# Splitting the attention output from PSUM on ScalarE and VectorE, and issuing the value products by the time left in two modelled queues

**Profile.** How to read it: one execution, slowest core, us unless ns; L and a number is a source line. 1 busy time by engine, 2 the same in 40 slices (tenths; PEclk the granted TensorE clock), 3 DMA queues, 4 the chain that set the end, 5 groups by cost and what they waited for, 6 DMA issues and landing times. The chain is left out here.

```text
span 3615.7 us, 54576 instructions
## 1 busy us (share of the span) xinstructions
PE 3524.2 (97%) x20584; PEld 2506.3 (69%) x20584; DVE 2101.8 (58%) x4033; ACT 1367.8 (38%) x2592; POOL 2093.0 (58%) x804
## 2 busy tenths in 40 slices
PE   8999999799999999999999999999986999999999
PEld 6888888455555555555555555555536999999999
DVE  4444444677777777777777777777733222222222
ACT  2111111246566656556655565566552000000000
POOL 1222211369999999999999999999980111111110
PEclk9999999789999999999999999999997999999999
DMA  4333333412202211220221122022005222222221
GB/s 149 104 101 101 109 107 92 95 36 65 59 20 65 71 34 44 65 65 13 69 67 42 37 65 65 24 60 65 19 16 161 88 70 93 70 93 70 86 76 53
DMA packets 275845, 251.86 MB, mean 70 GB/s; under 512 B 58184, under 2 KB 212296, under 8 KB 275536
## 3 DMA queue, kind: packets, MB, share of 16 engines
q1 hardware_dynamic: 267344, 248.94, 24.0%
q10 hardware_dynamic: 8320, 0.52, 0.2%
HBM read 151.88 MB, written 96.47 MB: 69 GB/s over the span
## 5 line engine op out<-in xcount | busy, mean ns | idle before, releaser
L856 POOL TENSOR_TENSOR p_probs<-p_probs 128x2048 f32<-128x2048 f32 (+3 forms) x474 | 1753.4, 3708 | 175.9 <-PE p_o L975 84.0
L1032 DVE TENSOR_REDUCE p_mx<-p_sm 128x1 f32<-128x512 f32 (+3 forms) x2240 | 1387.6, 668 | 395.6 <-PE p_sm L934 242.3
L888 ACT ACTIVATE p_probs<-p_st 128x512 f32<-128x512 f32 (+1 forms) x2240 | 1161.9, 588 | 678.0 <-PE p_sum L975 274.4
L934 PE MATMUL p_sm<-p_k_st,p_q_st 96*128 96x512 f32 x1536 | 603.1, 419 | 4.1 <-DVE p_mx L1032 1.4
L958 PE MATMUL p_st<-p_q_st,p_k_st 98*128 98x512 f32 x1536 | 602.5, 430 | 3.0 <-ACT p_probs L888 2.4
L975 PE MATMUL p_o<-p_probs,p_v_st 128*32 128x512 f32 (+3 forms) x5120 | 572.9, 537 | 0.0
L1211 POOL TENSOR_TENSOR p_res<-p_x,p_bias 128x1024 f32<-128x1024 f32 x32 | 76.7, 2397 | 748.3 <-DMA out_dram<-p_res 700.3
L958 PEld LDWEIGHTS p_st<-p_q_st,p_k_st 98*128 98x128 f32 x1536 | 284.3, 191 | 281.4 <-ACT p_probs L888 207.4
L934 PEld LDWEIGHTS p_sm<-p_k_st,p_q_st 96*128 96x128 f32 x1536 | 288.2, 192 | 153.0 <-DVE p_mx L1032 84.2
L220 POOL TENSOR_TENSOR p_rot<-p_by_cos,p_by_sin 128x1280 f32<-128x1280 f32 x32 | 94.7, 2961 | 482.2 <-DVE p_by_sin L363 482.2
L93 PE MATMUL p_qkv<-p_w_hi,p_xt_hi 128*128 128x512 f32 x768 | 309.4, 403 | 2.5 <-DVE p_xt_lo L349 2.5
(11 more groups left out here) (125 smaller groups left out, 4053.4 us busy)
## 6 DMA issues: line engine op xcount, KB each, us to landing
p_q_st<-q_halves SPq DMA_DIRECT2D x192, 256.0 KB, 4.5
p_x<-in_L_attn_hidden_states SPq DMA_DIRECT2D x64, 512.0 KB, 4.5
q_halves<-p_f_hi SPq DMA_DIRECT2D x32, 512.0 KB, 3.3
q_halves<-p_f_lo SPq DMA_DIRECT2D x32, 512.0 KB, 4.1
o_halves<-p_o_hi SPq DMA_DIRECT2D x64, 256.0 KB, 2.2
o_halves<-p_o_lo SPq DMA_DIRECT2D x64, 256.0 KB, 2.1
p_o_hi<-o_halves SPq DMA_DIRECT2D x32, 512.0 KB, 4.2
p_o_lo<-o_halves SPq DMA_DIRECT2D x32, 512.0 KB, 5.3
```

Of the source, the lines that this page charges most:

```text
L856: pool.tensor_tensor(total, total, probs[:, t % NP, :, q0:BANK], ALU.add).then_inc(add_ok, 1)
L888: act.activation(out, src, ACT.Exp, scale=SM_SCALE).then_inc(p_ok, 1)
L934: mm = pe.matmul(sm[:, at, :], queries(h0), k_st[u][0:MROW, x * BANK:(x + 1) * BANK], start=True, stop=True)
L1032: dve.tensor_reduce(out, src, AX.X, ALU.max).then_inc(piece_used, 1)
```

**Starting point.**

| what | value |
| --- | --- |
| median of three runs | 3612.61 us (3610.9 to 3614.25) |
| the profiled execution's own time | 3617.44 us |
| its span in the profile | 3615.7 us |
| TensorE busy over the span | 3524.2 us, 97% |
| GpSimd busy over the span | 2093.0 us, 58% |
| VectorE busy over the span | 2101.8 us, 58% |
| ScalarE busy over the span | 1367.8 us, 38% |
| ScalarE's copy of `o_ps` (line 894), mean of one | 596 ns |
| full-array matmuls of 512 columns in attention, from start to start | about 0.235 us |
| waits of TensorE's value products for GpSimd, 740 to 2730 us | 1.5 us |

**Task.**

```python
xn = layernorm(x)
q, k, v = rope(xn @ Wq.T), rope(xn @ Wk.T), xn @ Wv.T     # 32 query heads, 8 key/value heads of 32
attn = softmax(causal(q @ k.T / sqrt(32)))                  # 4 query heads share a key head
out = x + (attn @ v) @ Wo.T + lora_ffn(xn)                  # top 2 of 8 experts of rank 16
```

**Patch.** ScalarE rounds the high half and VectorE subtracts the low half, both from the product that VectorE now leaves in `sum_ps`; GpSimd only adds. TensorE's next row sum waits until the low half is taken. `choose` no longer counts undone banks of the two rings, but takes the time until which VectorE's and ScalarE's modelled queues hold work: values go when each engine that could be fed holds 1700 ns, and go on while none of these is dry. One modelled cost, that of a masking matmul of 128 columns, goes from 109 to 62 ns.

```diff
+    RESERVE = 1700
...
-            [("norm", *chunk_before)] if t == sums.chunk_sums[c][0] and g + c else [])
+            [("lower", *chunk_before)] if t == sums.chunk_sums[c][0] and g + c else [])
...
-    def behind(self, kind):
-
-        name, per = ("bank", N_USES) if kind == "max" else ("exp", NB)
-        ks = range(max(0, self.at[kind] - RING), self.at[kind])
-        return sum(self.done.get((name, *divmod(k, per)), self.now + 1) > self.now for k in ks)
...
-        fed = {k: self.behind(k) for k in ("max", "logits")}
-        feed = [k for k in fed if k in can]
+        feed = [k for k in ("max", "logits") if k in can]
+        dry = {k: self.free[e] + sum(x[3] for x in self.queue[e]) for k, e in (("max", "dve"), ("logits", "act"))}
         if "value" in can:
-            full = min(fed.values()) == RING
-            go_on = self.mode == "values" and all(fed[k] for k in feed)
+            full = all(dry[k] >= self.now + self.RESERVE for k in feed)
+            go_on = self.mode == "values" and all(dry[k] > self.now for k in feed)
             if full or go_on or not feed:
                 return "value"
-        return min(feed, key=lambda k: (fed[k], k == "max")) if feed else None
+        return min(feed, key=dry.get) if feed else None
...
-                end = self.run(kind, [full(wide)] * heads + ([full(x * P)] if use[0] == "part" else []))
+                end = self.run(kind, [full(wide)] * heads + ([("full", max(62, 0.453 * x * P))] if use[0] == "part" else []))
...
-                free = [("halves", *divmod(n - 2, CH))] if n > 1 else []
-                self.post("dve", ("norm", g, c), 2350, [("value", g, e), ("take", g, c)] + free)
-                self.post("pool", ("halves", g, c), 1900, [("norm", g, c)])
-                self.post("sp", ("store", g, c), 760, [("halves", g, c)])
+                self.post("dve", ("norm", g, c), 2350, [("value", g, e), ("take", g, c)])
+                self.post("act", ("upper", g, c), 600, [("norm", g, c)])
+                self.post("dve", ("lower", g, c), 690, [("upper", g, c)])
+                self.post("sp", ("store", g, c), 760, [("lower", g, c)])
...
-            def halves(g, c):
-                n = CH * g + c
-                wait_alone(pool, norm_ok, n + 1, waited)
-                wait_after_start(pool, o_out[c % 2], 32 * (CH // 2 * g + c // 2))
-                pool.tensor_copy(o_hi[:, c % 2, :], o_n[:, c % 2, :]).then_inc(oh_ok, 1)
-                pool.wait_ge(oh_ok, n + 1)
-                pool.tensor_tensor(o_lo[:, c % 2, :], o_n[:, c % 2, :], o_hi[:, c % 2, :].bitcast(F32),
-                                   ALU.subtract).then_inc(ol_ok, 1)
...
+            def upper(g, c):
+
+                n = CH * g + c
+                act.wait_ge(norm_ok, n + 1)
+                wait_after_start(act, o_out[c % 2], 32 * (CH // 2 * g + c // 2))
+                act.activation(o_hi[:, c % 2, :], sum_ps[:], ACT.Copy).then_inc(oh_ok, 1)
...
-                    wait_after_start(pe, norm_ok, CH * g + c)
+                    wait_after_start(pe, ol_ok, CH * g + c)
...
-                wait_after_start(dve, ol_ok, n - 1)
-                dve.tensor_tensor(o_n[:, c % 2, :], o_raw[:, c % 2, :], sum_ps[:], ALU.mult).then_inc(norm_ok, 1)
+                dve.tensor_tensor(sum_ps[:], o_raw[:, c % 2, :], sum_ps[:], ALU.mult).then_inc(norm_ok, 1)
+
+            def lower(g, c):
+
+                dve.wait_ge(oh_ok, CH * g + c + 1)
+                dve.tensor_tensor(o_lo[:, c % 2, :], sum_ps[:], o_hi[:, c % 2, :].bitcast(F32),
+                                  ALU.subtract).then_inc(ol_ok, 1)
```

More of the change, by code:

```diff
@@ L743, in attention @@
         recip_t = s.sb("recip_t", [P, BANK // HD], F32)
-        o_n = s.sb("o_n", [P, 2, BANK], F32)
         o_hi = s.sb("o_hi", [P, 2, BANK], F32R)
@@ L856, in add @@
                 pool.tensor_tensor(total, total, probs[:, t % NP, :, q0:BANK], ALU.add).then_inc(add_ok, 1)
[L858 to L862, removed]
+            for _, g, t in plan["pool"]:
+                add(g, t)
         @block.scalar
@@ L894, in take_o @@
                 act.activation(o_raw[:, c % 2, :], o_ps[:], ACT.Copy).then_inc(o_left, 1)
+            def upper(g, c):
[3 more added lines that the diff above has]
+                act.activation(o_hi[:, c % 2, :], sum_ps[:], ACT.Copy).then_inc(oh_ok, 1)
             for kind, g, n in plan["act"]:
-                if kind == "exp":
+                if kind == "upper":
+                    upper(g, n)
+                elif kind == "exp":
                     exponential(g, n)
@@ L1060, in _ @@
                     normalise(g, n)
+                elif kind == "lower":
+                    lower(g, n)
                 elif ORDER[n][0] == "turn":
```

**Outcome.** About level: a run takes 0.29% more time than it did.

The changed kernel takes 3624.64 us (median of 8 runs, 3622.22 to 3627.64); the kernel before, run beside it, 3614.11 us (8 runs, 3610.9 to 3616.09). The ratio is 1.0029, 95% interval 1.0019 to 1.0039: slower by 10.5 us.

A forecast was written before the change was run, and what follows sets the result against it. The prediction took TensorE to bound the attention stage, put no direct cost on the moved work, and counted one visit saved per chunk, 64 x 0.18 = 12 us. It forecast 3600 us, range 3574 to 3624.

The forecast's parts named there:

- TensorE bounds the stage, and work on the others counts only through its order.: Attention stage: TensorE busy 498.08 of 500 us; moved work is worth only what it does to TensorE's order.
- The moved halves have room on ScalarE and VectorE, and no direct cost.: Attention: 122 us leave GpSimd, VectorE gets 44, ScalarE 38; both have idle time, so no direct cost was put on the end.
- The new rule and the free GpSimd save one visit per chunk, 64 x 0.18 = 12 us.: TensorE's order in attention: fewer switches between full-array and value matmuls, one visit saved per chunk, 12 us in all.
- A visit costs 0.18 us.: TensorE in attention: entering and leaving one stretch of value matmuls costs about 0.18 us, read from one visit shown.
- The counter-case: hand-overs hold up exponentials and maxima, 0.25 us per chunk, giving 3628 us.: Attention: two new ScalarE/VectorE hand-overs make TensorE wait about 0.25 us per chunk, 3628 us; slower by over 0.2%: chance 0.24.

**Why the prediction was wrong.**

The main cause of the measured 10.5 us is the order that the new plan gives the engines, TensorE's above all. With that order and the halves back on GpSimd, the kernel took 3627.04 us against 3613.72; with the old order and the moved halves, 3621.3. TensorE's order has 558 visits (a visit is a stretch of value products, which use 32 columns of the array, between two full-array matmuls) where it had 527, and a steady group takes 125.74 us instead of 125.07: 0.51 us of it at the two ends of two more visits, 0.17 in waits for the rings of PSUM banks that ScalarE and VectorE empty.

*TensorE bounds the stage, and work on the others counts only through its order.* Right. GpSimd lost 6% of its load in the stage, and no microsecond of it came back: TensorE had waited for it 1.5 us in all.

*The moved halves have room on ScalarE and VectorE, and no direct cost.* Right in the order that was planned with them: with and without them that order took 3624.64 and 3627.04 us, which the intervals don't tell apart. In the old order, with the halves put in at its modelled times, they cost 7.6 us, in waits. Their cost in the changed kernel is indirect, through the order, as the next step shows.

*The new rule and the free GpSimd save one visit per chunk, 64 x 0.18 = 12 us.* This step failed, by its sign first. Attention has 31 visits more, not 64 fewer. The new rule of `choose` alone did save visits, 9 of them, but its order let the rings run low, and the kernel took 3648.65 us; the moved halves alone added 15 visits, and it took 3642.3; the whole change adds 31. The plan, which fixes the order when the program is built, tells why each visit ended: ends because a row sum waited for GpSimd fell from 60 to 31, ends because a value step waited for an exponential rose from 367 to 415. It is tempting to conclude that an early GpSimd splits the visits, because value steps no longer collect behind a late row sum. The plans speak against that as the main cause. With the new rule alone, and the halves still on GpSimd, the first count falls too, to 34, and there are fewer visits. The old plan, with halves that take no modelled time on any engine, has only 16 such ends, and still 527 visits. The changed plan, with its halves taking no modelled time on ScalarE and VectorE, has 528 visits instead of 558: 10 more than the rule's own 518 with GpSimd free, and 30 more again with the 600 and 690 ns that a chunk's halves take on the two engines that feed on TensorE's logits. So in the plans most of the added visits come with the work that ScalarE and VectorE got, not with GpSimd's relief. No kernel with these altered plans was run; what they would take on the chip is not shown. In the trace GpSimd is early: its waits for exponentials went from 26.3 to 181.9 us, and nothing was gained by it.

*A visit costs 0.18 us.* Too low. The estimate took the entry (0.085 us above a full step) and the exit of the one visit that it read (0.09). Over the visits of the kernel before (800 to 2600 us) the medians are 0.092 at the entry and 0.114 at the exit (steps of 512 columns), and the first full matmul after a visit takes 0.102 more, which the estimate left out: 0.31 together. With 62 visits added to the kernel before, the stage showed 0.34 each, and the whole kernel 0.43 with a wait that a delayed bank caused. The plan has the same error: it charges 88 ns for each switch, 0.18 per visit, and its modelled end for the changed kernel lies 4.6 us before that for the kernel before.

*The counter-case: hand-overs hold up exponentials and maxima, 0.25 us per chunk, giving 3628 us.* It came near the measured time, for another reason. The moved halves cost 0.11 us per chunk where the order was not planned with them, and nothing that can be told in the changed kernel, where VectorE waited 0.7 us in all for the high halves.

What stays open: which share of the new order's cost could be had back. Joining two visits per group of the changed kernel, which brings it to 528 visits, gave back 0.58 us per group at borders and in value steps and lost 0.37 in waits; its 3622.51 us can't be told from the changed kernel's time. So fewer visits alone do not undo the loss: visits and waits for the rings come together in an order.

**What to carry to other kernels.**

Before counting on a second engine's relief, look at what waits for it on the engine that bounds the stage; here that was 1.5 us, and the relief turned into waits of GpSimd itself. Work that is moved onto the engines that feed on the bounding one can change its order even where they have idle time; count its switches in the built plan before and after. Judge a new order of the bounding engine by two sums together, its switches and its waits for buffers: the orders with the fewest switches were not the fastest, and two parts of a change that cost 35 and 29 us alone cost 10.5 together.

**What the runs showed of the hardware.**

A round trip between full-array matmuls and those of 32 columns costs 0.31 us beyond the work, by the medians of the start times in the kernel before: 0.092 at the entry, 0.114 at the exit, 0.102 on the first full matmul after it. The Trainium skill, "TensorEngine Tiling (Array Packing)", section Key Properties, says that changing the tiling mode drains TensorE; the gaps at the entry and the exit agree with it, and the last of the three, after the return, was not expected. The value matmuls also have another number format, plain fp32. At the entry that is not the cause: the transposes of the maxima, plain fp32 on the whole array, start in the steady groups 0.23 to 0.27 us after a full matmul of 512 columns, where the first value matmul starts about 0.33 us after one. Nor is it at the exit: from the last value matmul of a step of 384 columns it takes 0.417 us to such a transpose in the kernel before, and 0.416 to other full matmuls in the changed one. For the third cost no run tells width and format apart.

Busy shares hide all this. Between 1700 and 2200 us TensorE shows 498.08 us busy in the kernel before and 499.28 in the slower one, since overlapping matmuls with modelled ends cover the gaps; only the starts told the two apart.
